# A graph-attention layer with a product-key expert layer: the order of GpSimd's query subtraction, preparation and low weight product

### What is the reference?

```python
x = x + _L0_gnn_ref(_layernorm(x, axis=-1), adj, W_w, W_b, a)
x = x + _L0_ffn_ref(_layernorm(x, axis=-1)[None], ...)[0]
...
    q = (hidden_states @ Wq.T + bq).reshape(b, s, H, QD)          # 8 heads of 128
    mu = jnp.mean(q, axis=-1, keepdims=True)
    var = jnp.mean((q - mu) ** 2, axis=-1, keepdims=True)
    q = (q - mu) / jnp.sqrt(var + 1e-05) * ln_g + ln_b
    q0, q1 = (q[..., :HALF], q[..., HALF:])
    s0 = jnp.einsum('bshq,eq->bshe', _l2norm(q0), _l2norm(keys0))  # 128 keys each
    s1 = jnp.einsum('bshq,eq->bshe', _l2norm(q1), _l2norm(keys1))
    sc0, ix0 = jax.lax.top_k(s0, K)                                # K = 16
    sc1, ix1 = jax.lax.top_k(s1, K)
    cs = (sc0[..., :, None] + sc1[..., None, :]).reshape(b, s, H, K * K)
    ci = (ix0[..., :, None] + ix1[..., None, :]).reshape(b, s, H, K * K)
    fs, pos = jax.lax.top_k(cs, K)
    fi = jnp.take_along_axis(ci, pos, axis=-1)
    w = jax.nn.softmax(fs, axis=-1)
    inner = jnp.einsum('bsd,bshkd->bshk', hidden_states, expert_down[fi])
    act = jax.nn.gelu(inner, approximate=False)
    out = jnp.einsum('bshk,bshko->bso', act * w, expert_up[fi])
```

### What does the change do?

In every turn that makes queries for a later group, GpSimd waits for `ones0`, that is until VectorE's expansion is done, before it subtracts the queries. The low weight product comes behind `prepare` instead of ahead of it. No instruction of work is added or taken away, and the other engines' programs stay as they were.

```diff
                     sums(g + 1, 0)
+                    hold(pool, S_["ones0"], g + 1)
                     if more:
                         lows(g + 2)
-                    low(g)
                     if more:
                         prepare(g + 2)
+                    low(g)
                     sums(g + 1, 1)
                     arguments(g + 1, 0)
```

### What does the profiler show before the change?

The page is one execution under the profiler, slowest core; times in us unless marked ns, Lnnn a source line. Parts: engine busy times, 40 slices in busy tenths (PEclk is TensorE's granted clock), DMA queues, the critical chain, the costliest instruction groups (busy, mean ns, idle before and its releaser), DMA issues.

```text
span 1618.2 us, 52015 instructions
## 1 busy us (share of the span) xinstructions
PE 1297.8 (80%) x19515; PEld 1048.9 (65%) x19515; DVE 1403.6 (87%) x5976; ACT 1086.4 (67%) x1662; POOL 570.6 (35%) x836
## 2 busy tenths in 40 slices
PE   3856799999999997116878898887898887898645
PEld 2534699999999997103444765765765765765544
DVE  5575699999999997886799999999999999999844
ACT  2765799888888983334347668669668679668531
POOL 0110000000000001700256766766766766766650
PEclk9965799999999999555656777788777798777767
DMA  7989221121212211311000000000000000000000
GB/s 188 161 204 261 94 89 47 49 87 47 89 47 65 71 47 46 99 65 34 1 1 2 15 13 5 16 15 2 16 15 2 16 15 2 16 15 1 15 14 8
DMA packets 36357, 80.62 MB, mean 50 GB/s; under 512 B 7515, under 2 KB 26510, under 8 KB 35981
## 3 DMA queue, kind: packets, MB, share of 16 engines
q1 hardware_dynamic: 27544, 53.27, 9.6%
q0 software_dynamic: 3744, 22.14, 7.1%
q10 hardware_dynamic: 4820, 1.85, 0.5%
HBM read 85.22 MB, written 13.95 MB: 61 GB/s over the span
## 4 chain that ended last, share of the span: by engine, by line
PE 25%; DVE 18%; ACT 5%; issue 4%; POOL 0%; DVEq 0%; DMA 0%; POOLq 0%; ACTq 0%
PE f_psb L1266 5%; PE f_psz L72 5%; PE f_psb L1256 4%; PE f_pss L1169 3%; DVE f_idx L1488 2%; PE f_psq L72 2%; PE f_psz L1195 2%; DVE f_zr L1477 2%; DVE f_idx L1483 2%; DVE f_oa L1557 2%; DVE f_top L1481 2%; DVE f_top L1473 2%; PE f_psb L1218 1%; DVE f_ob L1534 1%; DVE f_cr L1508 1%
## 5 line engine op out<-in xcount | busy, mean ns | idle before, releaser
L528 ACT ACTIVATE g_amask<-yT,g_nv 128x1664 fp8e4<-128x1664 f32 x256 | 407.5, 1670 | 50.7 <-PE g_acc L606 41.7
L606 PE MATMUL g_acc<-g_xo,g_amask 128*128 128x132 f16 (+1 forms) x3584 | 216.3, 216 | 3.8 <-DVE g_amask L577 2.8
L606 PEld LDWEIGHTS g_acc<-g_xo,g_amask 128*128 128x128 fp8e4 x3584 | 203.6, 96 | 4.2 <-DVE g_amask L577 3.0
L698 POOL TENSOR_SCALAR r_flag<-adjd 128x208 f32<-128x208 f32 x1 | 0.9, 932 | 495.3 <-POOLq L503 495.3
L606 PE MATMUL g_acc<-g_xo,adjT 128*128 128x66 f16 x4576 | 168.2, 193 | 7.9 <-DMA g_nv<-negv 7.9
L561 DVE TENSOR_SCALAR g_dmask<-yT,g_nv 128x1664 fp8e4<-128x1664 f32 x160 | 166.1, 1081 | 0.0
L606 PEld LDWEIGHTS g_acc<-g_xo,adjT 128*128 128x128 fp8e4 x4576 | 151.2, 97 | 8.4 <-DMA g_nv<-negv 8.4
L577 DVE SCALAR_TENSOR_TENSOR g_amask<-g_amask,adjT 128x832 uint32<-128x832 uint32 x128 | 130.6, 1020 | 12.2 <-ACT g_amask L528 12.0
L606 PE MATMUL g_acc<-g_xo,g_dmask 128*128 128x132 f16 (+1 forms) x2176 | 134.9, 206 | 0.0
L1256 PE MATMUL f_psb<-f_wob,f_oa 92*128 92x32 f16 x1664 | 90.7, 188 | 48.9 <-DVE f_oa L1557 47.9
L606 PEld LDWEIGHTS g_acc<-g_xo,g_dmask 128*128 128x128 fp8e4 x2176 | 127.2, 96 | 0.0
(11 more groups left out here) (265 smaller groups left out, 3419.1 us busy)
## 6 DMA issues: line engine op xcount, KB each, us to landing
yT<-in_adj POOLq DMA_DIRECT2D x25, 831.8 KB, 10.7
g_xo<-scratch_x SPq DMA_DIRECT2D x16, 858.0 KB, 6.1
yT<-scratch_u SPq DMA_DIRECT2D x16, 832.0 KB, 4.5
f_x<-scratch_x SPq DMA_DIRECT2D x26, 128.0 KB, 2.1
out<-f_x SPq DMA_DIRECT2D x25, 128.0 KB, 1.7
scratch_x<-wqT SPq DMA_DIRECT2D x6, 429.0 KB, 12.4
p_xs<-in_x SPq DMA_DIRECT2D x3, 768.0 KB, 7.8
r_xs<-in_x SPq DMA_DIRECT2D x3, 768.0 KB, 7.4
```

Source lines behind the costliest of these rows:

```text
L528: ins = s_.activation(buf[n][:, c, :], ub[s], ACT.Sign, bias=nv[s][:, UNIT * j + c:UNIT * j + c + 1], scale=-1.0, saturate=False)
L606: return t_.matmul(acc[s][:, b, at:at + cols], weights, moving, start=first, stop=False, skip_group_check=True)
```

### How long did it take before?

| | |
|---|---|
| time, median of 3 executions | 1617.21 us (1616.74 to 1625.33) |
| profiled execution: its own time | 1620.06 us |
| profiled execution: span | 1618.2 us |
| granted TensorE clock, mean | 0.806 |
| busy share PE / DVE / ACT / POOL | 80% / 87% / 67% / 35% |
| chain of waits: PE / DVE / ACT / issue / POOL | 25% / 18% / 5% / 4% / 0% |

### What was expected?

VectorE, with the PE chain its one-hots release, was taken to bound a turn. The period becomes 14.5 + 15.1 + 34.3 = 63.9 us, +3.5 us, times 11 turns +38: 1655 us, range 1632 to 1670.

### What happened to the run time?

Slower: a run takes 1.7% more time than it did.

| | before | after |
|---|---|---|
| time, median | 1617.21 us (3 executions); 1619.09 us (5, beside the changed kernel) | 1647.62 us (1643.88 to 1649.15, 5) |
| ratio to before, 95% interval | | 1.0168, [1.015, 1.0187] |
| span of the profiled execution | 1618.2 us | 1644.7 us |
| granted TensorE clock, mean | 0.806 | 0.800 |
| start of one last expansion step to the next, mean of 11 turns | 60.65 us | 62.94 us |

A forecast was written before the change was run, and what follows sets the result against it.

The forecast's parts named there:

- the product would follow the preparation: On GpSimd, the low product (7.93 us) runs only after deviations and preparation (4.05 us), ending at 1182.1 instead of 1172.7.
- the sums would come about 15.1 us after the deviations: On GpSimd, the second half of the candidate sums follows the low product, coming at 1185.2 us; formed by 1179.98 before.
- VectorE's second selection would wait for them: On VectorE, the second selection, near 1181.4 us before, waits for the candidate sums and starts 3.8 us later.
- The stall that goes away: In VectorE's eight one-hot compares (3.63 us, seven took 1.50 elsewhere), some 1.8 us of stall under GpSimd's query subtraction goes.
- a selection that isn't held: The other side: early deviations leave only the 1.8 us stall, 11 turns save 20 us, 1598 us; faster given 0.08.
- a period of 63.9 us: One expert turn: 14.5 us expansion to deviations, 15.1 to the sums, 34.3 to the next expansion.
- VectorE's way from the second selection to the next expansion: The last part of the turn, 34.3 us, said to have no slack on VectorE, with the PE chain shifting alike.
- The growth: Each of the 11 expert turns gets longer by 3.5 us, +38 us in all.
- A step that missed: On GpSimd, both subtractions run behind the expansion, about 1161.1 to 1165.4 us, still ahead of the statistics that read them.
- Nothing gained by the earlier preparation: The earlier deviations buy nothing, since TensorE and ScalarE did not wait for GpSimd there.

### Why was the prediction right?

**The main cause.** The change lets GpSimd's low product (7.94 us) begin only once the standard deviations have come and been prepared, and GpSimd makes the second half of the candidate sums behind it. VectorE, which was busy 98% of two windows of 43 us before, now stands waiting for these sums 57.0 us in 11 turns (5.2 us each). With the moved product alone, without the new wait ahead of the subtractions, the kernel took 1643.14 us beside 1618.71 before, so the order carries nearly the whole loss. With the whole change but only half of the product's columns multiplied (4.06 us for 7.94, the low part of the weights then wrong in the other half) it took 1622.91 us against 1647.62. The granted clock is no rival: it was 0.806 in the profiled executions of the kernel before (1620.06 us) and of the one with the moved product alone (1643.18 us).

**Direction and mechanism.** The forecast was 1655 us with a range of 1632 to 1670, and 1647.62 was measured. It said that the product would follow the preparation, that the sums would come about 15.1 us after the deviations, and that VectorE's second selection would wait for them. From the end of the deviations (1182.32 + 0.27 = 1182.59 us) to that selection (1197.66) it was 15.07 us in the turn shown, and 15.16 on average. So the cost was foreseen by its cause and not by luck; its size was put too high.

**The stall that goes away.** Some 1.8 us a turn were expected from the compares; the expansion got shorter by 1.65 us on average, and the eight compares fell from 3.63 to 1.70 us. With the wait for the expansion alone the kernel took 1610.15 us beside 1618.71: this part is a gain by itself, 8.6 us, though 11 times 1.65 is 18 and the forecast put it at 20 for a selection that isn't held. In the whole change it buys nothing, as VectorE only arrives earlier at sums that hang on the deviations; with both parts the kernel is no faster than with the order alone (ratios 1.0168 and 1.0159, intervals that overlap).

That the stall comes from GpSimd's subtraction shows in the traces: before, one compare took up to 2.22 us, where the median is 0.28, while a subtraction of 2.12 to 2.22 us ran, and with the subtractions behind the expansion none took over 0.30. With the sums put ahead of the low product one one-hot took up to 4.66 us while the product and the two short operations behind it ran. The Trainium skill, "SBUF — State Buffer", section "SBUF: two separate sides", says of the port pair that VectorE and GpSimd share that it is an exclusive lock: whichever starts first, a GpSimd instruction or a VectorE instruction in a two-port performance mode or with two inputs in SBUF, gets it for the whole instruction, and the other fully blocks. The traces agree in what they show of the holding up; in which mode the compares and one-hots ran, no run here shows.

**The term that was mis-sized.** The forecast added up a period of 63.9 us: 14.5 from the start of the expansion to the deviations, 15.1 to the sums, and 34.3 on VectorE's way from the second selection to the next expansion, with no slack in it. Measured over the 11 turns the three are 14.13, 15.16 and 33.66, in all 62.94 before rounding. The way is the term that was furthest off, and its mechanism was missed. The turn it was read from has 34.45 us, but over the 11 turns before the way was 35.05 us, from 33.25 to 37.71, and VectorE waited 13.5 us in all for ScalarE (1.2 us a turn). Arriving later, VectorE found those results ready: the way became 33.66 us, 1.4 us a turn given back. The growth was put at +3.5 us a turn (63.9 less the 60.3 that the forecast took for a turn is 3.6), and +2.29 was measured. Part of that difference is the turn before: the two products it was read from start 60.19 us apart, and the mean is 60.65. From mean to mean, a wait of 5.3 us less a stall of 1.65 is 3.6 us a turn, near the forecast; less the 1.4 given back it is the 2.3 that was measured.

**A step that missed.** The subtractions were to stay ahead of the statistics that read them. In 6 turns of the changed kernel TensorE waited for them, 8.7 us in all and up to 2.6. It is a small share, but the deviations, on which the new wait hangs, come later as well. The wait of the selection is 33.4 us with the moved product alone and 57.0 with the wait for the expansion added, 2.15 us more a turn. Of this 1.39 us is VectorE coming earlier (its expansion is shorter by that), and 0.71 us is the deviations coming later after the start of the expansion, 14.13 us for 13.42. TensorE's waits for the subtractions grew by 0.70 us a turn (8.7 us in all after 1.0), which matches the latter; that one causes the other was not tested.

**Nothing gained by the earlier preparation.** The forecast said that the earlier preparation buys nothing. TensorE and ScalarE had not waited for it before, with one exception of 2.8 us among the 11, and no run shows a gain from it.

### What carries over to other kernels?

An instruction moved behind a wait delays everything that its engine's queue has behind it: look at who reads that later work, here VectorE, which waits for the sums and not for the product. A long GpSimd operation needs a place where VectorE runs operations that it doesn't hold up. Beside VectorE's top-k the product of 7.94 us cost nothing that showed: the stretch from the last expansion step to the first selection took 16.18 us with the whole product in it, and 16.24 in the kernel after, with at most the first 2 us of it there. With the sums put ahead of the product the wait for them was gone, but the product ran into VectorE's one-hots and cost 4.25 us a turn there (8.73 us for 4.48), most of the 5.2 us of wait that its place had removed; the kernel took 1641.05 us. With half of the product's columns in the same place it ended before the one-hots, and the kernel took 1609.45 us. Read slack as a mean over all turns, not from one turn, since small waits ahead of the new one are given back first.

### What did the runs show of the hardware?

GpSimd can be the one held up as well. Beside VectorE's last expansion step (two inputs, 2.29 us) the subtraction took up to 3.73 us, and behind it, in all 22 cases of the kernel after, 2.12 to 2.13:

```profile
L1608 POOL TENSOR_TENSOR f_ql<-f_qT,f_qh x20: 2123/2496/3734, 914.6 to 1465.4; 128x1024 f16<-128x1024 f32 x20
```

```profile
L1608 POOL TENSOR_TENSOR f_ql<-f_qT,f_qh x22: 2117/2128/2134, 860.5 to 1491.2; 128x1024 f16<-128x1024 f32 x22
```

The first line is of the kernel before, the second of the one after (ns, least, median and most).

An operation that is held up doesn't always get in when the one that holds it up ends. With the sums ahead of the low product, VectorE's first one-hot began under the product in all 12 turns that have one on GpSimd. In nine it took 3.46 to 4.01 us and ended behind the product, and the next two took 0.50 and 0.96 to 0.97 us against GpSimd's two short operations. In the other three it took 4.65 to 4.66 us, until both short operations had ended too. What decides between the two is not shown.
